# Local attention: normalisation ahead of the subtraction, the mask in four 64x64 identity products, the bound of the sums of squares on GpSimd

## The diff under test

VectorE no longer bounds the sums of squares; GpSimd does, between the sines and the power. On VectorE the normalisation is issued before the subtraction of the maxima instead of after it. The mask table holds two halves, each repeated on both halves of the partitions, and each PSUM bank's mask is written by two products of a 64x64 identity: bank 0 from partitions 0 to 63, bank 1 from partitions 64 to 127.

```diff
@@ -98,7 +98,7 @@
         ident = sb("ident", [128, 128])
         identb = sb("identb", [128, 128], bf16)
         shiftm = sb("shiftm", [128, 128])
-        bandm = sb("bandm", [128, CH * 128], bf16)
+        bandm = sb("bandm", [128, 2, CH * 128], bf16)
         ropel = sb("ropel", [128, 4, DL])
         scales = sb("scales", [128, 4, DL])
         tab = sb("tab", [128, 4, DL])
@@ -236,7 +236,7 @@
 
 
         consts = [(shiftm[:, :], ins["c_shift"]),
-                  (sq[:, 0:128], ins["c_band"]), (ropel[:, :, :], ins["c_ropel"]), (tabx[:, :, :], ins["c_tabx"]),
+                  (sq[:, 0:256], ins["c_band"]), (ropel[:, :, :], ins["c_ropel"]), (tabx[:, :, :], ins["c_tabx"]),
                   (selin[:, :], ins["c_sel"])]
         N_CONST = len(consts) + 3
         N_SC, N_WF_IN = 6, 4 + 2 * NJ + 2
@@ -546,7 +546,10 @@
                     g, b = layer * NS + s, s % 2
                     eng.wait_ge(l_qktc.sem, after(l_qktc, g))
                     for c in range(2):
-                        eng.matmul(ps[:, LB_S + c, :], identb[:, :], bandm[:, :], start=True, stop=True)
+                        r = slice(DL * c, DL * (c + 1))
+                        for half in range(2):
+                            eng.matmul(ps[64 * half:64 * (half + 1), LB_S + c, :], identb[r, r], bandm[r, half, :],
+                                       start=True, stop=True)
                     for h in range(HL):
                         r, c, i = DL * (h % 2), h % 2, h // 2
                         q = qkT[r:r + DL, b, i * 128:(i + 1) * 128]
@@ -713,8 +716,9 @@
             eng.wait_ge(setup_a, 2)
             eng.wait_ge(setup_u, 1)
             eng.activation(onesb[:, :], ident[:, :], ACT.Identity, scale=0.0, bias=1.0).then_inc(setup_a, 1)
-            eng.activation(bandm[:, :].rearrange("p (a b) -> p a b", a=CH),
-                           bc(sq[:, 0:128].unsqueeze(1), [128, CH, 128]), ACT.Copy).then_inc(setup_b, 1)
+            for half in range(2):
+                eng.activation(bandm[:, half, :].rearrange("p (a b) -> p a b", a=CH),
+                               bc(sq[:, 128 * half:128 * (half + 1)].unsqueeze(1), [128, CH, 128]), ACT.Copy).then_inc(setup_b, 1)
 
             def step_x(t, active):
                 def exps(k):
@@ -933,7 +937,7 @@
         @block.vector
         def _(eng):
             begin(eng, x_stat, x_mv, x_ve, x_norm, x_q, x_max, x_rsum, x_o, x_res,
-                  x_stat2, x_mv2, x_ve2, y_in, l_hh, l_hr, l_ss, l_ssc, l_t1, l_add, l_rot, l_max, l_sub, l_rsum, l_o, y_attn,
+                  x_stat2, x_mv2, x_ve2, y_in, l_hh, l_hr, l_ss, l_t1, l_add, l_rot, l_max, l_sub, l_rsum, l_o, y_attn,
                   f_stat, f_mv, f_ve, f_norm, f_hid)
             eng.memset(nhalf[:, :], -0.5).then_inc(setup_n, 1)
             eng.memset(vl[:, :, :, DL:DL + 1], 1.0).then_inc(setup_v, 1)
@@ -1120,13 +1124,6 @@
                     eng.tensor_reduce(ss[:, b, :], sq[:, :].rearrange("p (h d) -> p h d", d=DL), AX.X, ALU.add)\
                        .then_inc(l_ss.sem, 1)
 
-                def clamp():
-                    s = t - L_ROT
-                    g, b = layer * NS + s, s % 2
-                    eng.wait_ge(l_ss.sem, after(l_ss, g))
-                    eng.wait_ge(l_rn.sem, after(l_rn, g - 2))
-                    eng.tensor_scalar(ssc[:, b, :], ss[:, b, :], 1e-24, None, ALU.max).then_inc(l_ssc.sem, 1)
-
                 def add_sines():
                     s = t - L_ROT
                     g, b = layer * NS + s, s % 2
@@ -1192,16 +1189,16 @@
                     unit_norm(0)
                 if active(L_ROT):
                     squares()
-                    clamp()
                     cosines()
                     add_sines()
                 if active(L_HT):
                     split_tokens()
                 if active(L_SCORE):
                     maxima()
-                    subtract()
                 if active(L_ROT) and t > L_ROT:
                     unit_norm(t - L_ROT)
+                if active(L_SCORE):
+                    subtract()
                 if active(L_WEIGH):
                     inv_sums()
                     o_norm()
@@ -1288,7 +1285,7 @@
 
         @block.gpsimd
         def _(eng):
-            begin(eng, x_rstd, x_k, x_topp, x_bo, x_rstd2, l_rn, l_t2, f_yb, f_rstd, x_plus)
+            begin(eng, x_rstd, x_k, x_topp, x_bo, x_rstd2, l_ssc, l_rn, l_t2, f_yb, f_rstd, x_plus)
             eng.memset(vx[:, :, :, :], 0.0).then_inc(setup_p, 1)
             eng.memset(onesx[:, :], 0.0).then_inc(setup_p, 1)
             eng.memset(topp[:, :, :], 0.0).then_inc(setup_p, 1)
@@ -1369,6 +1366,13 @@
                                           bc(tab[:, 1:4:2, dst].unsqueeze(2), [128, 2, HL, H2]), ALU.mult)\
                            .then_inc(l_t2.sem, 1)
 
+                def clamp():
+                    s = t - L_ROT
+                    g, b = layer * NS + s, s % 2
+                    eng.wait_ge(l_ss.sem, after(l_ss, g))
+                    eng.wait_ge(l_rn.sem, after(l_rn, g - 2))
+                    eng.tensor_scalar(ssc[:, b, :], ss[:, b, :], 1e-24, None, ALU.max).then_inc(l_ssc.sem, 1)
+
                 def inv_norm():
                     s = t - L_ROT
                     g, b = layer * NS + s, s % 2
@@ -1378,6 +1382,7 @@
 
                 if active(L_ROT):
                     rotary()
+                    clamp()
                     inv_norm()
 
             def step_f(layer, t):
@@ -1430,6 +1435,7 @@
     shift = np.eye(128, k=1, dtype=f)
     i, j = np.arange(T)[:, None], np.arange(T)[None, :]
     band = np.where((i < j) | (i > j + 64), f(-1e30), f(0))
+    band = np.concatenate([np.tile(band[0:64], (2, 1)), np.tile(band[64:128], (2, 1))], axis=1)
 
     t = np.arange(T, dtype=f)
     inv = (f(1.0) / f(10000.0) ** (np.arange(0, DX, 2, dtype=f) / f(DX))).astype(f)
```

## What the kernel has to compute

```python
def l2norm(t):
    return t / jnp.clip(jnp.linalg.norm(t, axis=-1, keepdims=True), 1e-12)
...
q = l2norm(q) * qs
k = l2norm(k) * ksc
q, k = rotary_xpos(q, k)
o = local_attention(q, k, v)        # 8 heads of 64, window 64
...
sim = jnp.einsum('bhwid,bhwjd->bhwij', bq, bk)
mask = (i < j) | (i > j + WINDOW) | (j == -1)
sim = jnp.where(mask, -jnp.finfo(sim.dtype).max, sim)
attn = jax.nn.softmax(sim, axis=-1)
out = jnp.einsum('bhwij,bhwjd->bhwid', attn, bv)
```

## The kernel as it stood

| What | Value |
|---|---|
| Median of three runs | 1006.05 us (1005.99 to 1012.99) |
| The profiled execution's own time | 1005.0 us |
| Its span | 1003.2 us |
| Granted TensorE clock | 0.987 |
| Busy: TensorE matmul, weight load | 94%, 81% |
| Busy: VectorE, ScalarE, GpSimd | 84%, 72%, 59% |
| Chain that ended last | TensorE 41%, VectorE 37%, issue 19%, ScalarE 2% |
| One step of local attention, start of the cosines (L1110) to the next | 8.56 us (424.89 to 433.45) |

### One profiled run, no edit

The page is one execution under the profiler, slowest core; times in us unless marked ns, Lnnn a source line. Parts: engine busy times, 40 slices in busy tenths (PEclk is TensorE's granted clock), DMA queues, the critical chain, the costliest instruction groups (busy, mean ns, idle before and its releaser), DMA issues.

```text
span 1003.2 us, 32033 instructions
## 1 busy us (share of the span) xinstructions
PE 944.4 (94%) x11882; PEld 811.8 (81%) x11944; DVE 842.9 (84%) x1760; ACT 722.9 (72%) x1707; POOL 587.4 (59%) x616
## 2 busy tenths in 40 slices
PE   4999999999789999999999899689999999998998
PEld 3788888898667777777877899578877787787998
DVE  3678878787589999999997777689999999996775
ACT  2666656666468888888886666488888888885664
POOL 2454444544377777777775432577777777773553
PEclk9999999999989999999999999799999999999999
DMA  7200100000000000000000000000000000000011
GB/s 212 58 3 3 36 7 3 4 3 4 1 2 1 2 1 2 2 2 2 2 2 1 12 2 2 21 2 2 2 2 2 2 2 2 2 2 2 23 34 32
DMA packets 17744, 12.55 MB, mean 13 GB/s; under 512 B 4876, under 2 KB 16056, under 8 KB 17592
## 3 DMA queue, kind: packets, MB, share of 16 engines
q1 hardware_dynamic: 17592, 10.50, 3.7%
HBM read 8.40 MB, written 2.10 MB: 10 GB/s over the span
## 4 chain that ended last, share of the span: by engine, by line
PE 41%; DVE 37%; issue 19%; ACT 2%; DVEq 1%; SPq 1%; POOL 0%; DMA 0%; ACTq 0%
PE ps L668 8%; DVE top L1154 7%; DVE t L1110 7%; DVE rot L1144 7%; DVE ss L1120 7%; PE ps L403 6%; PE ps L452 6%; PE ps L349 4%; PE ps L683 4%; PE ps L354 2%; DVE y_all L1189 2%; PE ps L359 2%; DVE hhi L1096 1%; PE ps L644 1%; PE ps L422 1%
## 5 line engine op out<-in xcount | busy, mean ns | idle before, releaser
L1377 POOL TENSOR_TENSOR rn<-ssc,nhalf 128x16 f32<-128x16 f32 x64 | 241.9, 3779 | 11.0 <-DVE ssc L1128 4.5
L1368 POOL TENSOR_TENSOR t<-raw,tab 128x512 f32<-128x512 f32 x128 | 163.1, 1296 | 141.0 <-DVE rot L1144 128.8
L725 ACT ACTIVATE probX<-ps 128x1024 f32<-128x1024 f32 x64 | 67.3, 1051 | 73.3 <-PE ps L359 73.0
L668 PE MATMUL ps<-hTf,w 128*128 128x128 f32 (+1 forms) x768 | 98.6, 278 | 0.0
L1311 POOL TENSOR_TENSOR kT<-kraw,tabx 128x512 f32<-128x512 f32 x32 | 40.6, 1268 | 98.7 <-ACT kraw L734 98.7
L1398 POOL TENSOR_TENSOR rstd<-ve,nhalf 128x1 f32<-128x1 f32 x64 | 36.2, 565 | 102.9 <-DVE ve L1226 102.9
L1246 DVE SCALAR_TENSOR_TENSOR hid<-ps,b,gate 128x128 f32<-128x128 f32 (+1 forms) x192 | 58.6, 342 | 41.0 <-PE ps L668 37.7
L538 PEld LDWEIGHTS ps<-ident,rot 128*128 128x128 f32 x512 | 56.8, 144 | 42.3 <-DVE rot L1144 36.9
L493 PE MATMUL ps<-wr,hr 128*128 128x512 f32 x192 | 88.4, 460 | 2.3 <-ACT sq L824 1.3
L668 PEld LDWEIGHTS ps<-hTf,w 128*128 128x128 f32 (+1 forms) x768 | 88.1, 179 | 0.0
L994 DVE TENSOR_REDUCE top<-ps 128x8 f32<-128x1024 f32 x64 | 78.0, 1218 | 11.6 <-PE ps L349 9.5
(11 more groups left out here) (133 smaller groups left out, 2674.4 us busy)
## 6 DMA issues: line engine op xcount, KB each, us to landing
out_dram<-x_all SPq DMA_DIRECT2D x8, 256.0 KB, 2.3
wqkv<-L_ffn_wqkv_dram SPq DMA_DIRECT2D x2, 768.0 KB, 6.8
w<-L_ffn_w_dram SPq DMA_DIRECT2D x2, 341.0 KB
x_all<-x_dram SPq DMA_DIRECT2D x1, 512.0 KB, 5.6
y_all<-ctx_dram SPq DMA_DIRECT2D x1, 512.0 KB, 6.8
wol<-L_ffn_wo_dram SPq DMA_DIRECT2D x2, 256.0 KB, 5.0
x_all<-x_dram SPq DMA_DIRECT2D x1, 256.0 KB, 3.4
y_all<-ctx_dram SPq DMA_DIRECT2D x1, 256.0 KB, 4.3
```

The costliest lines, as they stand in the source:

```text
L668: mm = eng.matmul(ps[0:rows(j), FB_UP[b][half], j * 128:(j + 1) * 128], w1[:, lo:lo + rows(j)], hTf[:, b, :], start=True, stop=True)
L1368: eng.tensor_tensor(w[:, :, :, dst], r[:, :, :, src], bc(tab[:, 1:4:2, dst].unsqueeze(2), [128, 2, HL, H2]), ALU.mult)\
L1377: eng.tensor_tensor(rn[:, b, :], ssc[:, b, :], nhalf[:, :], ALU.pow).then_inc(l_rn.sem, 1)
```

## Timing with the edit

New time over old: 1.052, so slower.

The changed kernel takes 1060.68 us (median of four runs, 1052.71 to 1062.55) where the kernel before took 1006.24 us (median of four runs): 1.052 times as long, 95% interval 1.045 to 1.059. The prediction was 988 us. The profiled execution took 1059.22 us, its span is 1057.4 us; before, 1005.0 and 1003.2 us.

The account below looks back on a forecast made before the run. VectorE was taken to bound local attention at 8.56 us a step; after the change a GpSimd loop of 4.02 + about 0.1 + 0.28 + 3.81 + 0.1 = 8.3 us, saving 17 to 18 us over about 63 steps: 988 us, between 978 and 1000.

Parts of the forecast that it names:

- VectorE sets the step, and the bound costs it 0.43 us: Local attention: VectorE bounds the kernel at 8.56 us a step; without the bound it alone would need 8.13 us.
- A loop through GpSimd closes at 8.3 us: Local attention, normalisation to normalisation through GpSimd's bound and power: 8.3 us, taken as the new step.
- about 0.28 us: The bound on GpSimd: 0.22 us for a small operation and some 0.06 us until its follower.
- The four mask products overlap: Mask on TensorE: four 512-column products overlap at least in pairs, no longer than two products of up to 0.38 us.
- four products one after the other: Mask on TensorE, strongest way to slower: adds some 0.4 us, step about 8.8 us, kernel 1020 us; slower given 0.08.
- at most 0.2 us to spare: TensorE's slack in the local attention step, which some 0.4 us of unoverlapped mask products would exceed.

## Review

### Why the prediction was wrong

**The main cause.** The bound of the sums of squares, moved to GpSimd, takes 1.15 us instead of the 0.25 us that it needs, because it starts 0.17 us into VectorE's cosines, whose two inputs both lie in SBUF, and stands until they end. It lies on the loop from one normalisation to the next (on VectorE the normalisation, the subtraction and what follows up to the sums of squares, on GpSimd the bound and the power), which came to 9.25 us where a step had taken 8.56: 0.69 us on average in 62 steps, 42.7 of the 54.2 us by which the profiled execution grew. With the cosines reading PSUM instead, and GpSimd's work left as it was, the bound took 0.25 us, the power that follows it 2.92 instead of 3.85 us, the step 8.18 us and the kernel 982.9 us. With the bound alone put back on VectorE the kernel took 995.4 us, 0.989 times the time before.

The Trainium skill, page "SBUF — State Buffer", section "Who interferes with whom", states that a VectorE instruction with two SBUF inputs contends with a GpSimd instruction that reads SBUF, and that the one to issue first makes the other wait. By that rule the bound waits behind the cosines, and the trace agrees: 1.15 us beside cosines from SBUF, 0.25 us beside cosines from PSUM, and in 61 of 64 steps the bound ended 0.10 to 0.12 us after the cosines, while in the 3 in which they were over it took 0.24 to 0.25 us.

**VectorE sets the step, and the bound costs it 0.43 us.** The prediction read this from the start of the bound to that of the next instruction. The interval was read correctly, but taken for work. Of the 0.52 us that the bound took on VectorE, about 0.35 were a wait for GpSimd's sines; it ended 0.04 us after them. With the new order alone, which makes the sums of squares end after the sines, the same instruction took 0.17 us on VectorE, the step 8.28 us and the kernel 991.3 us. So most of what the move was to bring was to be had without it.

**A loop through GpSimd closes at 8.3 us.** This was the prediction's new step: the way from the normalisation to GpSimd's bound, the bound, and the power with the way back. The path was right, and two of its three parts were right to 0.04 us: 4.08 us from the normalisation to GpSimd's bound (forecast 4.1 us), 3.94 us from the power to the next normalisation (forecast 3.9 us). The step that failed is the third, the bound itself at "about 0.28 us": it measured 1.23 us to the start of the power. 0.95 us too little, 62 times, is 59 us, and that is most of the distance between 988 and 1060.7 us. The price had been taken from a small GpSimd operation of the cross attention (0.22 us). In 30 of its 32 instances no VectorE instruction ran beside it, and in the other two a product with one input from PSUM; in local attention two-input SBUF operations fill the place to which the bound was moved. The price was right for the operation and wrong for its neighbour. That the loop would close at 8.3 us with a bound of 0.28 us is an estimate (4.08 + 0.28 + 3.94 = 8.30 us): no run had that bound together with a power of 3.8 us in its steady steps.

**The four mask products overlap.** That held: from the weight load of the mask to that of the scores 0.34 us instead of 0.63. Alone the four products left the kernel's time unchanged (ratio 0.999, 0.994 to 1.004), as VectorE sets the step. The way to a slower kernel that the prediction had named, four products one after the other, did not occur; the slower kernel came by a term that it had counted as settled. Its "at most 0.2 us to spare" for TensorE rested on no row; with the new order alone and two products, where TensorE's matmuls fill 99.2 of 100 us, the step was 8.28 us, 0.28 us under the step before.

**The parts do not add.** Alone, the order takes 0.28 us off the step, the mask nothing, and the bound on GpSimd adds 0.56 us (9.12 us, kernel 1041.4 us); all three together add 0.69 us. With the bound on GpSimd, the new order no longer saves a wait: it puts the subtraction between the normalisation and the sums of squares and so the cosines and the bound later on the loop (the cosines end 5.12 us after the start of the normalisation, where with the bound alone moved they end after 4.99 us).

What stays open: 5.3 us, between the two layers and behind the last normalisation, were not traced to a cause. In both stretches the granted clock of the changed kernel fell to 1.2 GHz for a part of the time (mean 0.66 of full speed from 570 to 575 us, 0.79 from 965 to 970 us), and that of the kernel before, in the same work, did not (1.00 from 540 to 555 and from 908 to 923 us); what this cost was not measured. The 6.2 us in front of the first normalisation are of the size by which runs of the kernel before differ among themselves; they arise in the cross attention, where eight of TensorE's matmuls took 2.08 instead of 1.16 us between 22 and 37 us, and the execution profiled with the new order alone was slow there too.

### What to carry to other kernels

The price of a GpSimd operation is that of the operation plus what VectorE reads at that moment: take it from a row where the same neighbour runs, or look at what VectorE does at the place to which it will be moved. Before an operation is moved off the limiting engine, ask whether its own row is longer than its size warrants (0.52 us for 16 columns, ending with another engine's instruction); then it may be a wait, and another order may remove it where it stands. Where a move closes a loop through two engines, the slack of that loop (here 8.56 less 8.3 us) is all that a mis-sized term may use up.

### What the runs showed of the hardware

The wait goes both ways: cosines that started while GpSimd's sines ran took 1.68 us instead of 1.21, and the sines, overtaken by cosines between their two instructions, took 3.47 us instead of 2.51.

The power on GpSimd waits in the same way. Over the eight traces it took 3.80 to 3.95 us in all 439 instances in which it started during a VectorE operation with two SBUF inputs, and 2.90 to 2.93 us in the 73 others; some 0.9 us of the costliest GpSimd row are a wait. But VectorE is not held by the power: with the cosines reading PSUM, the sum with the sines, both inputs in SBUF, started 0.74 us into it and took its usual 1.22 us. The Trainium skill, page "SBUF — State Buffer", section "SBUF: two separate sides", says that whoever gets there first keeps the other out for the whole instruction; of the two GpSimd operations here, the sines made VectorE wait (the 1.68 us above), and the power did not.
